# Where q and k are split into two float32r pieces in a masked attention layer with LayerNorm

### What does this kernel compute?

```python
q, k, v = (heads(x @ W + b) for W, b in ((Wq, bq), (Wk, bk), (Wv, bv)))
scores = einsum('bhqd,bhkd->bhqk', q, k) / sqrt(64) + where(adj, 0, -9e15)[:, None]
ctx = einsum('bhqk,bhkd->bhqd', softmax(scores), v)
out = layernorm(x + ctx.reshape(32, 256, 384) @ Wf + bf)
```

### What does the change do?

The float32 tile `qk` goes. ScalarE writes `qk_hi` straight from PSUM with the bias, in two instructions per chunk; VectorE computes `qk_lo` as (PSUM + bias) - `qk_hi`, in two instructions per chunk, at three places of its slot. GpSimd's subtraction goes, and its `x_low` of slot 0 stands ahead. The scores now wait for `qk_lo` of the next chunk instead of the float32 copy.

```diff
-        qk = sb("qk", [P, C, 2, T])
...
             def scores(s, c, par):
                 wait(pe, qk_done[c], s + 1)
                 if c < 2:
-                    wait(pe, qk_out_done[c + 1], s + 1)
+                    wait(pe, qk_done[c + 1], s + 1)
...
-            def qk_out(n, c, par):
+            def qk_high(n, c, par):
                 wait(act, qk_mm[c], n + 1)
-                wait(act, qk_done[c], n)
-                act.activation(qk[:, c, 0, :], qk_bank(c, par)[:, 0:T], ACT.Identity, bias=bcol[:, 0, c:c + 1])
-                act.activation(qk[:, c, 1, :], qk_bank(c, par)[:, T:2 * T], ACT.Identity, bias=bcol[:, 1, c:c + 1]
-                               ).then_inc(qk_out_done[c], 1)
-
-            def qk_high(n, c):
-                wait(act, qk_out_done[c], n + 1)
                 wait(act, s_mm[2 * c], n)
                 wait(act, s_mm[2 * c + 1], n)
-                act.copy(qk_hi[:, c], qk[:, c]).then_inc(qk_hi_done[c], 1)
+                for e in range(2):
+                    a = act.activation(qk_hi[:, c, e, :], qk_bank(c, par)[:, e * T:(e + 1) * T], ACT.Identity,
+                                       bias=bcol[:, e, c:c + 1])
+                a.then_inc(qk_hi_done[c], 1)
...
-            def first_qk_low(c):
-                dve.wait_ge(qk_hi_done[c], 1)
-                dve.tensor_tensor(qk_lo[:, c], qk[:, c], qk_hi[:, c].bitcast(F32), ALU.subtract
-                                  ).then_inc(qk_done[c], 1)
+            def qk_low(n, c, par):
+                wait(dve, qk_hi_done[c], n + 1)
+                for e in range(2):
+                    d = dve.scalar_tensor_tensor(qk_lo[:, c, e, :], qk_bank(c, par)[:, e * T:(e + 1) * T],
+                                                 bcol[:, e, c:c + 1], qk_hi[:, c, e, :].bitcast(F32),
+                                                 ALU.add, ALU.subtract)
+                d.then_inc(qk_done[c], 1)
...
 # VectorE, opening: first_qk_low(c) becomes qk_low(0, c, 0) at the same three places
 # VectorE, slot:
                     layer_norm(s - 2, 1, par)
+                if has(s + 1):
+                    qk_low(s + 1, 0, old)
                 if has(s):
                     turn_blocks(s, 4, par)
+                if has(s + 1):
+                    qk_low(s + 1, 1, old)
+                if has(s):
                     turn_blocks(s, 5, par)
                 if has(s + 1):
                     make_mask(s + 1, old)
...
                     for j in range(J):
                         normalise(s - 2, j, par)
+                if has(s + 1):
+                    qk_low(s + 1, 2, old)
...
 # GpSimd, slot:
-            def qk_low(n, c):
-                wait(pool, qk_hi_done[c], n + 1)
-                pool.tensor_tensor(qk_lo[:, c], qk[:, c], qk_hi[:, c].bitcast(F32), ALU.subtract
-                                   ).then_inc(qk_done[c], 1)
...
-                first = isinstance(s, int) and s == 0
-                if has(s + 2) and not first:
+                if has(s + 2):
                     x_low(s + 2, par)
                 if has(s - 2):
                     for j in range(J):
                         inv_std(s - 2, j)
-                if has(s + 1):
-                    for c in range(C):
-                        qk_low(s + 1, c)
-                if first:
-                    x_low(s + 2, par)
```

More of the change, by code:

```diff
@@ L121, in build @@
         ctx_hi_done, v_done = sems("ctx_hi_done", 2), sems("v_done", J)
-        qk_out_done, qk_hi_done = sems("qk_out_done", C), sems("qk_hi_done", C)
+        qk_hi_done = sems("qk_hi_done", C)
         mask_done, blocks_done = sem("mask_done"), sem("blocks_done")
         masked, inv_done = sems("masked", HEADS), sems("inv_done", HEADS)
-        ctx_lo_done = sems("ctx_lo_done", 2)
+        ctx_lo_done, qk_done = sems("ctx_lo_done", 2), sems("qk_done", C)
         y_done, stats_done, mean_done = sems("y_done", J), sems("stats_done", J), sems("mean_done", J)
@@ L130, in build @@
         x_lo_done, resid_done = sem("x_lo_done"), sem("resid_done")
-        probs_done, qk_done = sems("probs_done", HEADS), sems("qk_done", C)
+        probs_done = sems("probs_done", HEADS)
         rstd_done = sems("rstd_done", J)
@@ L533, in opening @@
                 for c in range(C):
-                    qk_out(0, c, 0)
-                    qk_high(0, c)
+                    qk_high(0, c, 0)
                 x_high(1, 1)
@@ L544, in opening @@
                 for c in range(C):
-                    qk_out(1, c, 1)
-                    qk_high(1, c)
+                    qk_high(1, c, 1)
                     if c == 0:
@@ L568, in slot @@
                     for c in range(C):
-                        qk_out(s + 1, c, 1 - par)
-                        qk_high(s + 1, c)
+                        qk_high(s + 1, c, 1 - par)
                     for j in range(J):
@@ L683, in opening @@
                 dve.wait_ge(bcol_in, 16)
-                first_qk_low(0)
+                qk_low(0, 0, 0)
                 dve.wait_ge(w_in[V_PART], 16)
                 dve.tensor_copy(w_hi["v"][:], w_raw["v"][:]).then_inc(v_w_hi_done, 1)
-                first_qk_low(1)
+                qk_low(0, 1, 0)
                 make_mask(0, 0)
@@ L691, in opening @@
                                   ).then_inc(v_w_lo_done, 1)
-                first_qk_low(2)
+                qk_low(0, 2, 0)
             def slot(s, par, after):
```

### What did one profiled run look like?

One profiled execution on the slowest core, in us unless ns is written; L12 is line 12 of the kernel. 1 busy time (PEld: TensorE's weight loads), 2 busy tenths in 40 slices (PEclk: granted clock), 3 DMA queues, 4 the chain that ended last, 5 costly groups with the idle time before them and its releaser, 6 DMA issues.

```text
span 590.4 us, 15275 instructions
## 1 busy us (share of the span) xinstructions
PE 580.8 (98%) x4843; PEld 535.3 (91%) x4843; DVE 462.8 (78%) x1607; ACT 423.4 (72%) x1261; POOL 472.8 (80%) x419
## 2 busy tenths in 40 slices
PE   9999999999999999999999999999999999999995
PEld 8989999999999999999999999999999999999974
DVE  6669777788777798777797777887777887777976
ACT  6887786677786677776677776677866777866780
POOL 0799788888788987888878888887888878889682
PEclk9999999999999999999999999999999999999998
DMA  8346466565555575555665555665656655565662
GB/s 253 89 124 157 118 165 160 160 177 145 147 160 158 159 181 138 152 158 159 163 162 152 153 159 158 171 147 151 161 159 159 179 140 151 151 168 135 170 177 80
DMA packets 69975, 91.56 MB, mean 155 GB/s; under 512 B 10304, under 2 KB 65856, under 8 KB 69952
## 3 DMA queue, kind: packets, MB, share of 16 engines
q1 hardware_dynamic: 69952, 91.27, 58.6%
HBM read 29.89 MB, written 12.58 MB: 72 GB/s over the span
## 4 chain that ended last, share of the span: by engine, by line
PE 97%; DVE 1%; POOL 1%; issue 0%; ACT 0%; POOLq 0%; DVEq 0%
PE bank_s L285 53%; PE bank_c L285 16%; PE bank_c L346 14%; PE bank_s L329 12%; PE bank_s L366 1%; PE bank_s L425 0%; PE bank_c L432 0%; PE bank_s L432 0%; POOL xT_lo L793 0%; DVE stats L662 0%; DVE y L657 0%; DVE probs L626 0%; POOL qk_lo L821 0%; POOL rstd L815 0%; DVE ctx_lo L638 0%
## 5 line engine op out<-in xcount | busy, mean ns | idle before, releaser
L809 POOL TENSOR_TENSOR probs<-probs,inv 128x512 f32<-128x512 f32 x192 | 197.9, 1040 | 88.1 <-DVE inv L633 85.0
L626 DVE CUSTOM_DVE_ANT_0 probs<-bank_s,mask 128x256 f32<-128x256 f32 x384 | 141.5, 419 | 99.9 <-PE bank_s L329 99.9
L486 ACT ACTIVATE probs<-probs,least 128x256 f32<-128x256 f32 x384 | 190.7, 515 | 1.0 <-DVE least L626 0.8
L821 POOL TENSOR_TENSOR qk_lo<-qk,qk_hi 128x512 fp32r<-128x512 f32 x93 | 122.8, 1344 | 4.2 <-ACT qk_hi L512 4.1
L646 DVE STREAM_TRANSPOSE blocks<-probs 128x512 f32<-128x512 f32 x186 | 124.5, 693 | 0.0
L503 ACT ACTIVATE qk<-bank_s,bcol 128x256 f32<-128x256 f32 x96 | 45.7, 476 | 105.8 <-PE bank_s L285 105.7
L346 PE MATMUL bank_c<-probsT,v 128*64 128x256 f32 x720 | 84.3, 383 | 0.0
L285 PE MATMUL bank_s<-xT_lo,wk_hi 128*128 128x256 f32 x288 | 80.5, 280 | 0.0
L285 PE MATMUL bank_s<-xT_hi,wk_hi 128*128 128x256 f32 x288 | 80.5, 279 | 0.0
L285 PE MATMUL bank_s<-xT_lo,wq_hi 128*128 128x256 f32 x288 | 80.4, 280 | 0.0
L285 PE MATMUL bank_s<-xT_hi,wk_lo 128*128 128x256 f32 x288 | 80.4, 279 | 0.0
(11 more groups left out here) (83 smaller groups left out, 1441.5 us busy)
## 6 DMA issues: line engine op xcount, KB each, us to landing
probsT<-blocks SPq DMA_DIRECT2D x480, 96.0 KB, 2.1
xT_raw<-xT_dram SPq DMA_DIRECT2D x32, 384.0 KB, 3.1
resid<-x_dram SPq DMA_DIRECT2D x32, 384.0 KB, 4.6
out_dram<-y SPq DMA_DIRECT2D x31, 384.0 KB, 4.9
adj_in<-adj_dram SPq DMA_DIRECT2D x32, 64.0 KB, 2.7
blocks<-blocks SPq DMA_DIRECT2D x16, 96.0 KB, 2.1
wq_raw<-wq_dram SPq DMA_DIRECT2D x3, 192.0 KB, 4.1
wk_raw<-wk_dram SPq DMA_DIRECT2D x3, 192.0 KB, 3.8
```

Source lines behind the costliest of these rows:

```text
L486: e = act.activation(probs[:, h, j, :], probs[:, h, j, :], ACT.Exp, bias=least[:, h, j:j + 1], scale=-1.0, accum_out=total[:, h, j:j + 1])
L626: m = dve.tensor_tensor_reduce(probs[:, h, j, :], score_bank(h, par)[:, j * T:(j + 1) * T], mask[par][:, j, :], -SCALE, LEAST_START, ALU.a ...
L809: pool.tensor_tensor(probs[:, h], probs[:, h], inv[:, h, :].unsqueeze(2).to_broadcast((P, J, T)), ALU.mult).then_inc(probs_done[h], 1)
L821: pool.tensor_tensor(qk_lo[:, c], qk[:, c], qk_hi[:, c].bitcast(F32), ALU.subtract).then_inc(qk_done[c], 1)
```

### What were the times without the change?

| | before |
|---|---|
| median time | 593.18 us |
| the profiled execution: its own time, its span | 592.59 us, 590.4 us |
| TensorE matmul busy | 580.8 us (98%) |
| VectorE busy | 462.8 us (78%) |
| ScalarE busy | 423.4 us (72%) |
| GpSimd busy | 472.8 us (80%) |
| TensorE busy in the stretch 200 to 320 us | 120.00 of 120.00 us, granted clock 1.00 |
| share of TensorE in the chain that ended last | 97% |
| TensorE's waits on other engines, whole span | 1.1, 1.1 and 0.9 us, once each |

### Faster or slower?

Run time went up by 0.62%.

The changed kernel takes 596.86 us (median of 6 runs, 594.96 to 597.61), beside 593.05 us for the kernel before on the same chip. The ratio is 1.0062, 95% interval 1.0048 to 1.0077: slower by 0.6%, or 3.8 us.

What follows compares the result with a forecast made beforehand. The prediction took TensorE to bound the kernel, with steady slots unchanged. The opening's loss of 1.2 us less slot 1's gain of 0.91 us summed to +0.3 us, giving 593.5 us, range 592.3 to 597.0.

Steps and rivals of the forecast that it cites:

- Within 0.2%: Whole kernel: the time stays within 0.2% of the kernel before; chance 0.67.
- slower by over 0.2%: Whole kernel: the time rises by more than 0.2%; chance 0.25.
- TensorE bounds the kernel: Whole kernel: TensorE busy for all of 200 to 320 us, so relieving ScalarE and GpSimd buys nothing by itself.
- VectorE has room for three more pairs: Steady slots: three pairs cost about 2.4 us, 2.6 at most, and fit VectorE's 3.07 us idle before the masks.
- The normalise gets short: Steady slots: without GpSimd's subtraction beside the normalise, about 0.9 us of VectorE comes back.
- So TensorE stays fed: Steady slots: the last pair ends near 311.9, before the scores of chunk 1 at 312.9, so TensorE need not wait.
- The opening loses 1.2 us: Opening: scores of chunk 1 wait for chunk 2's low piece, done near 14.6 instead of starting at 13.46; plus 1.2 us.
- Slot 1 gives back 0.91 us: Slot 1: TensorE's 0.91 us wait for x's low piece goes, since GpSimd makes it ahead of time.
- The strongest way to the other side: Steady slots: long normalise or VectorE 0.3 us late in each of 29 slots costs 9 us, 602 us; slower's chance 0.25.

### Why was the prediction right in its range and wrong in its sum?

The predicted time was 593.5 us, in a range of 592.3 to 597.0; 596.86 measured lies inside, close to its upper end and in part by luck: three of the six runs were over 597.0, and what made half of the loss stood in no step of the prediction. "Within 0.2%" had been given 0.67 and "slower by over 0.2%" 0.25; the kernel was slower by 0.6%. The main cause is a collision in the steady slots. GpSimd's addition of the output bias no longer stands behind GpSimd's q and k subtraction, but starts when its input lands. When it starts before VectorE's first normalise is done (at the latest 0.45 us behind its start in the traces; from 0.49 us on the pair kept its 0.87), VectorE is held until the addition is over, the low piece of chunk 2 is up to 1.6 us late, and TensorE loses 0.4 to 0.7 us. Holding the addition until the normalise is done gained 2.0 us in the changed kernel (594.86), about half of the 4.26 us between it and the kernel with all three causes mended (592.60), and 4.5 to 4.8 us where the opening and the end were mended already (597.14 and 597.44 down to 592.60, on three chips, with the kernel before at 592.97 to 593.03). With the addition held, the opening and the end together gave the other 2.26 us: in the profiles about 0.9 us for the order of VectorE's opening (1.28 us late after slot 1, and 0.33 with it mended) and 1.4 us for the late last block move. Mended alone, with the addition free, each took the median down by about as much (595.34 for the opening, 595.43 for the last block move), but these two medians hold the chance of how many collisions their runs had.

- *TensorE bounds the kernel, and work taken from ScalarE and GpSimd buys nothing by itself.* Right. The slot without a collision lasts 17.88 us before and after; GpSimd's busy time fell from 472.8 to 350.8 us, ScalarE's from 423.4 to 363.9, and the time rose.
- *VectorE has room for three more pairs, with the last one done near 311.9 on the clock of the kernel before.* Right for a quiet slot: the last pair began at 312.51 and took 0.87 us in a trace that runs 1.63 us late there, so it was done at 311.75.
- *The normalise gets short once GpSimd's subtraction is gone.* Right for that subtraction (the pair took 1.84 us in nearly every steady slot before and 0.87 after), but this is the step that failed: "So TensorE stays fed" took GpSimd for silent there. Freed GpSimd moved its next instruction, the bias addition, into the same place. It cost TensorE time in 2 slots of the one profile of the changed kernel (once with the normalise, once with the mask ahead of it), and in 2, 3, 8 and 8 in profiles of kernels with only the opening or the end or both mended.
- *The opening loses 1.2 us, since the low piece of chunk 2 stands behind the subtraction for wv.* Right, and near in size where the transfers were in time: in a profile with the same order of the opening, in which VectorE's cast of wv waited for nothing, the scores of chunk 1 started 1.37 us later than before. In the profile of the changed kernel they started 2.36 us later. The subtraction for wv was to start 0.4 us sooner and started 0.7 us later, because the cast before it waited 1.25 us for wv's transfer, with the low piece of chunk 1 behind it. That a late transfer ahead of the pieces holds them too had been left out.
- *Slot 1 gives back 0.91 us.* Nearly: 0.72 us.
- *The end.* Not in the sum at all. The change puts a low piece ahead of each of the last two transposes, which is free in the steady slots, since the transfers wait for the context of the batch before anyway (in the slot at 404 us the last transpose was done by 400.8 us and the transfers began at 403.30). The last block move has no such gate; its transfers started 3.95 us later than before, 1.28 more than the lateness of TensorE by then, and TensorE waited 1.42 us for them. With the two transposes put ahead of the low pieces in that slot alone, the wait was gone.
- *The strongest way to the other side: VectorE late by 0.3 us in each of 29 slots, 602 us.* The path was the right one, late low piece of chunk 2 behind a long normalise, but it strikes some slots for about 0.6 us each, not all, and by the bias addition, not by the normalise's old neighbour. One run of the kernel with opening and end mended, without a profile, did reach 601.99.

The Trainium skill, "SBUF — State Buffer", section "Who interferes with whom", says that VectorE in a 2-port mode and GpSimd contend for a shared pair of ports, and that whoever issues first keeps it for the whole instruction while the other fully blocks. The traces agree on both sides: at 401 us the second normalise ended only after the 1.81 us addition, and at 473 us, where the addition started after the second normalise had, it was the addition that took 2.01 instead of 1.82 us and the normalise pair kept its 0.87. Which mode VectorE was in, no view shows.

```profile
473.22 0.87 DVE L667 TENSOR_SCALAR y<-y,mean_var,rstd 128x384 f32<-128x384 f32 x2
473.75 2.01 POOL L806 TENSOR_TENSOR resid<-resid,bf_rows 128x768 f32<-128x768 f32 x1 [2.18 <-DMA resid<-x_dram]
```

Open stays how many collisions a run has and why that number shifts between runs and between kernels: with opening and end mended there were three in one profile and eight in another, and the median of that kernel was no lower than that of the changed kernel, though both edits gained alone (on another chip). The count explains most of its median run: of the 4.9 us that its span lies over the kernel before, 4.36 arose in the eight slots with a collision. The landing of the addition's input, 3.8 to 5.1 us after its issue, is wide enough to decide it, but no run here held it fixed. Open as well is what spreads the runs of the kernel with the addition held and nothing else mended over 2.37 us, with no collision in the steady slots of its profile.

### What carries over to other kernels?

When work is taken off an engine that seemed to cost nothing, ask what it will run next and beside what: here the removed subtraction had kept the next instruction out of the way, and its length was what had to be replaced, by a wait. An instruction that the bottleneck waits for should not stand behind one that another engine can hold up, nor behind one that waits for a transfer; look at the opening and at the last pass separately, since gates that hide a delay in the steady state are missing there. One profile does not give the size of an effect that depends on when a transfer lands; compare the medians of kernels with and without it.

### What did the runs show of the hardware?

- A VectorE `tensor_scalar` between SBUF tiles and a GpSimd addition in SBUF exclude each other: the normalise took 0.47 us alone and up to 2.05 us beside the addition (1.82 us), in the kernel after. The mask, from 8-bit input, went from 0.38 to 2.13 us beside GpSimd.
- The low piece, which reads one operand from PSUM and one from SBUF, was not held: 0.87 us for the pair at 312.51, beside an addition that ran from 312.48 for 1.82 us. That fits what the Trainium skill says in "SBUF — State Buffer", section "Who interferes with whom", that a VectorE instruction with at most one SBUF input and outside the 2-port modes does not contend.
- The splitting in one step takes two VectorE instructions of 128x256 with the bias, 0.88 us, in place of one GpSimd subtraction of 1.34 us and one ScalarE cast of 0.62 us.
